# Second attention of a two-layer network: the root of the normalisations on GpSimd, x normalised by ScalarE, attention weights scaled by VectorE

**Profile.** How to read it: one execution, slowest core, us unless ns; L and a number is a source line. 1 busy time by engine, 2 the same in 40 slices (tenths; PEclk the granted TensorE clock), 3 DMA queues, 4 the chain that set the end, 5 groups by cost and what they waited for, 6 DMA issues and landing times. The chain is left out here.

```text
span 1602.6 us, 23326 instructions
## 1 busy us (share of the span) xinstructions
PE 1314.2 (82%) x6723; PEld 1018.9 (64%) x6724; DVE 970.1 (61%) x2283; ACT 559.8 (35%) x1086; POOL 393.9 (25%) x570
## 2 busy tenths in 40 slices
PE   6999997249999999775678888878888826999996
PEld 3455455226666666433567777767777725999996
DVE  4574654732222222144989898989898864666663
ACT  2333321002112112122444444444444314567553
POOL 2110100012222222303233232323232203333321
PEclk9999998569999999887899989999899957999998
DMA  5000001832212222001001111111110134344300
GB/s 151 3 1 27 26 0 50 291 125 61 64 60 61 62 65 56 23 0 35 14 28 41 43 41 44 41 43 39 43 33 30 50 142 151 111 154 135 101 19 6
DMA packets 71621, 99.03 MB, mean 62 GB/s; under 512 B 13781, under 2 KB 58453, under 8 KB 71161
## 3 DMA queue, kind: packets, MB, share of 16 engines
q1 hardware_dynamic: 59065, 65.71, 12.3%
q0 software_dynamic: 11648, 32.14, 6.6%
q10 hardware_dynamic: 832, 0.26, 0.1%
HBM read 67.74 MB, written 31.46 MB: 62 GB/s over the span
## 5 line engine op out<-in xcount | busy, mean ns | idle before, releaser
L1545 PE MATMUL a_y_ps<-a_vwo,a1m_eT 128*128 128x256 f32 (+1 forms) x640 | 143.4, 379 | 0.0
L1037 PE MATMUL e_h_ps<-e_w,e_xT 128*128 x288 | 132.7, 604 | 0.9 <-ACT e_xT L1067 0.9
L1051 PE MATMUL e_y_ps<-e_w,e_hT 128*128 x576 | 133.4, 385 | 0.0
L1073 ACT ACTIVATE e_hT<-e_hT_ps 128x512 f32<-128x512 f32 x72 | 43.4, 603 | 249.6 <-PE e_hT_ps L1029 249.5
L1545 PEld LDWEIGHTS a_y_ps<-a_vwo,a1m_eT 128*128 128x128 f32 x640 | 119.2, 190 | 14.8
L1103 DVE TENSOR_TENSOR e_y<-e_y_ps,e_b_b 128x256 f32<-128x256 f32 x72 | 30.5, 424 | 143.7 <-PE e_y_ps L1051 143.7
L1051 PEld LDWEIGHTS e_y_ps<-e_w,e_hT 128*128 128x128 f32 x576 | 106.6, 190 | 15.2
L1097 DVE TENSOR_TENSOR e_h<-e_h_ps,e_b_b 128x512 f32<-128x512 f32 x72 | 49.8, 691 | 98.7 <-PE e_h_ps L1037 98.7
L1444 POOL TENSOR_TENSOR a1m_e_n<-a1m_e,a1m_rsum 128x616 f32<-128x616 f32 (+2 forms) x96 | 82.2, 884 | 90.9 <-DVE a1m_rsum L1714 88.7
L1964 PE MATMUL e_y_ps<-e_w_hi,e_hT_hi 128*128 128x256 f32 x320 | 92.5, 289 | 12.8 <-DVE e_hT_lo L2095 12.8
L1634 ACT ACTIVATE a1m_e<-a_space 128x1232 f32<-128x1232 f32 x32 | 39.4, 1231 | 164.9 <-DVE a_space L1771 164.9
(11 more groups left out here) (274 smaller groups left out, 3252.8 us busy)
## 6 DMA issues: line engine op xcount, KB each, us to landing
x_sb<-in_L_ffn_w_dram SPq DMA_DIRECT2D x16, 1024.0 KB
y_scratch<-e_y SPq DMA_DIRECT2D x72, 128.0 KB, 1.8
xn_scratch<-a0m_xn SPq DMA_DIRECT2D x4, 1024.0 KB, 4.5
e_w<-in_L_ffn_W_dram SPq DMA_DIRECT2D x2, 2048.0 KB, 10.2
e_w<-in_L_ffn_W_dram SPq DMA_DIRECT2D x4, 1024.0 KB, 14.8
xm_scratch<-a1m_xn SPq DMA_DIRECT2D x32, 128.0 KB, 1.7
xm_scratch<-x_sb SPq DMA_DIRECT2D x32, 128.0 KB, 1.8
out_dram<-x_sb SPq DMA_DIRECT2D x32, 128.0 KB, 1.8
```

Source lines behind the costliest of these rows:

```text
L1037: last = pe.matmul(h_ps[:, b, :], xT[:, b, k * P:(k + 1) * P], w1[:, k, es[b], :], start=(k == 0), stop=(k == KC - 1))
L1051: last = pe.matmul(y_ps[:, b, 0:D], hT[:, b, j * P:(j + 1) * P], w2[:, j, es[b], :], start=(j == 0), stop=(j == HC - 1))
L1545: last = pe.matmul(y_ps[:, t % 2, 0:D], eT[:, j, :], vwo[:, n, j, :], start=(j == 0), stop=(j == JT - 1))
```

**Old kernel.**

- median of 3 runs: 1602.69 us (1601.41 to 1608.66)
- profiled execution: its own time: 1604.31 us
- its span: 1602.6 us
- TensorE busy in the span: 1314.2 us (82%)
- VectorE busy: 970.1 us (61%)
- ScalarE busy: 559.8 us (35%)
- GpSimd busy: 393.9 us (25%)
- mean granted TensorE clock: 0.909 of full speed

**Reference program.**

```python
def layernorm(x, g, b):
    mu = jnp.mean(x, axis=-1, keepdims=True)
    var = jnp.var(x, axis=-1, keepdims=True)
    return (x - mu) * jax.lax.rsqrt(var + EPS) * g + b
...
q = (hidden_states @ Wq).reshape(B, N, NH, HD).transpose(0, 2, 1, 3)
q = layernorm(q, q_gamma, q_beta)
...
scores = jnp.einsum('bhnd,bhmd->bhnm', q, k) * scale
attn = jax.nn.softmax(scores, axis=-1)
out = jnp.einsum('bhnm,bhmd->bhnd', attn, v)
...
x = x + _L0_ffn_ref(_layernorm(x, axis=-1), ...)
x = x + _L1_xattn_ref(_layernorm(x, axis=-1), ctx_1024, ...)
x = x + _L1_ffn_ref(_layernorm(x, axis=-1), ...)
```

**Modification.** All inside the second attention:

- The 18 inverse roots of a slot are one power (exponent -0.5) on GpSimd; GpSimd also forms the shift -mean * root.
- The moments of x come from the aggregate of the batch-norm statistics; the mean square of the queries comes from squares that ScalarE scales.
- x is normalised, both times, by ScalarE (scale and bias of an activation) ahead of the exponentials.
- The attention weights are scaled by VectorE, at the start of its slot, right behind the sum and reciprocal, which also move there.
- The product that normalises the queries goes to the end of VectorE's slot, behind the maximum and the subtraction.
- The copies of gather indices are left out, and the loop over rows is written out on every engine.

TensorE's program per slot is the same. The core of the diff:

```diff
 GpSimd
-                def normalize(n, t):
-                    ...
-                        pool.tensor_tensor(to, e[:, :, a, s0:s1],
-                                           scale[:, :, a:a + 1].to_broadcast([P, G, s1 - s0]), ALU.mult
-                                           ).then_inc(en_ready, 1)
+                def roots(n, k):
+
+                    b = k % 2
+                    wait(pool, var_ready, n, k, 1, ROOTS)
+
+                    if has(n, k + 3):
+                        wait(pool, xn_ready, n, k + 3)
+                    wait(pool, xn2_ready, n, k - 4)
+                    pool.tensor_tensor(rstd[:, b, :], var[:, b, :], power[:], ALU.pow).then_inc(rstd_ready, 1)
+                    wait(pool, rstd_ready, n, k, 1, ROOTS)
+                    pool.tensor_tensor(mean_r[:, b, :], moment[:, b, 0, 0:2], rstd[:, b, 0:2], ALU.mult
+                                       ).then_inc(mean_scaled, 1)
+                    wait(pool, mean_scaled, n, k, 1, ROOTS)
+                    pool.tensor_tensor(shift[:, b, :], zeros[:], mean_r[:, b, :], ALU.subtract).then_inc(shift_ready, 1)
...
-                    if has(n, k + 1):
-                        normalize(n, k + 1)
-
-                program(pool, slot)
+                    if has(n, k + 5) or has(n, k - 2) or has(n, k + 3):
+                        roots(n, k)
...
 ScalarE
+                def write(n, k, t, j, rows, ready):
+                    wait(act, shift_ready, n, k, 1, ROOTS)
+                    act.activation(rows[:, t % 2, :], x_sb[:, TB * n + t, :], ACT.Identity,
+                                   bias=shift[:, k % 2, j:j + 1], scale=rstd[:, k % 2, j:j + 1]).then_inc(ready, 1)
...
                     if has(n, k - 3):
                         take_x2(n, k - 3)
+                    if has(n, k + 5):
+
+                        wait(act, full["xT"], n, k + 3)
+                        write(n, k, k + 5, 0, xn, xn_ready)
+                    if has(n, k - 2):
+                        ...
+                        write(n, k, k - 2, 1, xn2, xn2_ready)
                     if has(n, k + 2):
                         exponentials(n, k + 2)
 VectorE
+                    if has(n, k + 1):
+                        t = k + 1
+
+                        wait(dve, e_ready, n, t)
+                        wait(dve, en_ready, n, t - 2, 3, 3)
+                        chain.link(dve.tensor_reduce(rsum[:, t % 2, :], e_sb[:, t % 2, :].rearrange("p (h s) -> p h s", s=S),
+                                                     AX.X, ALU.add))
+                        dve.reciprocal(rsum[:, t % 2, :], rsum[:, t % 2, :]).then_inc(rsum_ready, 1)
+                        normalize(n, t)
                     if enters:
                         t = k + 5
                         for j in range(K0):
...
-                    if enters or leaves:
-                        dve.wait_ge(chain.sem, chain.base + chain.n)
-                        m0, v0, m1, v1 = (stats[:, :, c] for c in (1, 2, 4, 5))
-                        ...
+                    if enters or leaves or queries:
+                        wait(dve, rstd_ready, n, k - 2, 1, ROOTS)
+                        wait(dve, mean_scaled, n, k - 2, 1, ROOTS)
                     if queries:
                         t = k + 3
                         wait(dve, sq_ready, n, t)
...
+                    if enters or leaves:
+                        dve.wait_ge(chain.sem, chain.base + chain.n)
+                        for j in range(2):
+                            if (enters, leaves)[j]:
+                                chain.step(dve.bn_aggr(moment[:, b, :, j], stats[:, j, :]))
                     if enters or leaves or queries:
                         dve.wait_ge(chain.sem, chain.base + chain.n)
-                        rsqrt(dve, chain, rstd[:], var[:], tmp[:])
-                    if enters:
-                        ...
-                        dve.tensor_scalar(xn[:, t % 2, :], x_sb[:, TB * n + t, :], mv[:, 0, 0:1], rstd[:, 0:1],
-                                          ALU.subtract, ALU.mult).then_inc(xn_ready, 1)
-                    if queries:
-                        ...
-                    if leaves:
-                        ...
-                        dve.tensor_scalar(xn2[:, t % 2, :], x_sb[:, TB * n + t, :], mv[:, 1, 0:1], rstd[:, 1:2],
-                                          ALU.subtract, ALU.mult).then_inc(xn2_ready, 1)
+                        dve.tensor_scalar(var[:, b, :], moment[:, b, 1, :], EPS, None, ALU.add).then_inc(var_ready, 1)
                     if has(n, k + 2):
                         t = k + 2
                         wait(dve, s_done, n, t)
...
+                    if queries:
+                        t = k + 3
+
+                        wait(dve, rstd_ready, n, k, 1, ROOTS)
+                        ...
+                        dve.tensor_tensor(qn[:, t % 2, :].rearrange("p (h d) -> p h d", d=HD),
+                                          q_sb[:, t % 2, :].rearrange("p (h d) -> p h d", d=HD),
+                                          rstd[:, b, 2:VN].rearrange("p (h a) -> p h a", a=1).to_broadcast([P, HEADS, HD]),
+                                          ALU.mult).then_inc(qn_ready, 1)
```

More of the change, by code:

```diff
@@ L1342, in attention_1 @@
             YR = 4
-            index = sb3("index", [P, YR, K0], I32)
             yg = sb3("yg", [P, YR, K0, D])
-            stats, mv, tmp2, var2 = sb3("stats", [P, 2, 6]), sb3("mv", [P, 2, 2]), sb3("tmp2", [P, 2]), sb3("var2", [P, 2])
             VN = 2 + HEADS
-            var, rstd, tmp = sb3("var", [P, VN]), sb3("rstd", [P, VN]), sb3("tmp", [P, VN])
+            stats, moment = sb3("stats", [P, 2, 6]), sb3("moment", [P, 2, 2, VN])
+            var, rstd, power = sb3("var", [P, 2, VN]), sb3("rstd", [P, 2, VN]), sb3("power", [P, VN])
+            mean_r, shift, zeros = sb3("mean_r", [P, 2, 2]), sb3("shift", [P, 2, 2]), sb3("zeros", [P, 2])
             xn, xn2 = sb3("xn", [P, 2, D]), sb3("xn2", [P, 2, D])
@@ L1361, in attention_1 @@
             y_ps = c2.enter_context(nc.psum_tensor("a1_y_ps", [P, 2, 512], F32))
-            index_ready, combined, xn_ready, qn_ready, xn2_ready = (
-                sem3(s) for s in ("index_ready", "combined", "xn_ready", "qn_ready", "xn2_ready"))
+            combined, xn_ready, qn_ready, xn2_ready = (
+                sem3(s) for s in ("combined", "xn_ready", "qn_ready", "xn2_ready"))
             s_done, max_ready, s_taken, e_ready, rsum_ready, en_ready = (
@@ L1366, in attention_1 @@
             xT_hi_ready, y_done, y_taken = (sem3(s) for s in ("xT_hi_ready", "y_done", "y_taken"))
+            var_ready, rstd_ready, mean_scaled, shift_ready, root_consts = (
+                sem3(s) for s in ("var_ready", "rstd_ready", "mean_scaled", "shift_ready", "root_consts"))
             x_added, x_out, sq_ready, e_pads = (sem3(s) for s in ("x_added", "x_out", "sq_ready", "e_pads"))
@@ L1379, in attention_1 @@
             AHEAD, BEHIND = 6, 4
+            ROOTS = 6
             def has(n, k):
@@ L1404, in take, with program @@
                 return work[:, bank_of(kind, u), :]
-            def program(eng, slot, chain=None, per_row=0):
+            def program(slot):
                 for k in range(TB - AHEAD, TB):
                     slot(-1, k)
[L1410 to L1414, removed]
+                for n in range(NB):
                     for k in range(TB):
                         slot(n, k)
[L1417 to L1420, removed]
                 for k in range(BEHIND):
@@ L1450, in slot @@
                         t = k + AHEAD
-                        if isinstance(n, int) and TB * n + t == 0:
-                            copy_index(0, 0)
+                        i = TB * n + t
                         wait(pool, combined, n, t - YR)
-                        wait(pool, index_ready, n, t, K0, K0)
                         alone(pool, passed)
@@ L1458, in slot @@
                             pool.indirect_dma_start(yg[:, t % YR, j, :], None, y0_dram,
-                                                    bass.IndirectOffsetOnAxis(ap=index[:, t % YR, j:j + 1], axis=0)
+                                                    bass.IndirectOffsetOnAxis(ap=r0.slot[j][:, i:i + 1], axis=0)
                                                     ).then_inc(gathered[t % YR], 16)
[L1461 to L1465, removed]
                     if has(n, k - 1):
@@ L1471, in slot @@
                                            ).then_inc(x_added, 1)
-                    if has(n, k + 1):
-                        normalize(n, k + 1)
-                program(pool, slot)
+                    if has(n, k + 5) or has(n, k - 2) or has(n, k + 3):
+                        roots(n, k)
+                pool.memset(power[:], -0.5).then_inc(root_consts, 1)
+                pool.memset(zeros[:], 0.0).then_inc(root_consts, 1)
+                pool.wait_ge(root_consts, 2)
+                program(slot)
             @block.sync
@@ L1489, in slot @@
```

(72 more changed lines are left out.)

**After the run.** Slower: a run takes 3.0% more time than it did.

The changed kernel took 1652.39 us (median of 4 runs, 1650.41 to 1652.93) against 1603.87 us before (4 runs, 1601.41 to 1608.66): a ratio of 1.0297, 95% interval 1.0270 to 1.0323. It is slower, and outside the range that was forecast.

What follows compares the result with a forecast made beforehand. VectorE set the pace before; a loop through TensorE and VectorE, 15.5 to 17.2 us a tile against 15.87, would bind. Steady tiles +5, filling and draining about -10, unrolled loop about -5: -10 us, so 1593 us, range 1568 to 1614.

Steps and rivals of the forecast that it cites:

- the bound changes: Second attention: VectorE's savings, some 6 us dropped and about 2 added per tile, hardly reach the end; a TensorE-VectorE loop takes over.
- VectorE's part of the loop: From the maximum to the end of xT_lo: 4.5 us plus qn product 1.15, sum and reciprocal 1.65, scaling 1.45, giving 8.75.
- TensorE's part: From the end of xT_lo to the end of the scores: 6.7 to 8.4 us as the clock varies, likelier the lower half.
- the steady tiles: Some 28 tiles at 15.5 to 17.2 us against 15.87: -10 to +37 us in all, taken as +5.
- filling and draining: At both ends of the second attention's pipeline, the shorter root should save about 10 us.
- the 5 us forecast for the unrolled loop: Writing out the loop over rows should save about 5 us.
- The strongest way to the other side: TensorE's clock stays low in most tiles, or GpSimd's additions delay VectorE's scaling: about 17 us a tile, near 1615 us; slower 0.18.
- The other condition named with it: GpSimd's additions hold up VectorE's scaling of the weights: about 17 us a tile, near 1615 us.

**Why the prediction was wrong.**

The prediction was 1593 us (1568 to 1614), slightly faster; the kernel took 1652.39.

**The main cause, as measured.** The change puts VectorE's sum, reciprocal and scaling of the attention weights between the scores of one tile and xT_lo of the next (the low part of the split x), and TensorE starts the next scores only behind xT_lo. These 3.3 us, with ScalarE's exponentials ahead of them, lie in a loop through both engines, which sets the time of a tile: 8.40 us on TensorE and 8.93 on VectorE. With these operations alone moved back into the time in which VectorE waits for the scores, the kernel took 1521.36 us, 131 us less than the changed kernel and 5% less than before; a tile went from 17.33 to 12.69 us, 3.1 us less in VectorE's part and 1.6 in TensorE's, whose wait for xT_lo fell to 0.41 us and whose clock was 1.00 behind it.

**Right: the bound changes.** The prediction said that the 4 us of work a tile saved on VectorE would not reach the end, as the loop from xT_lo over the scores back to xT_lo takes over. It does: VectorE lost 129 us of work, 4.0 for each of 32 tiles, and now waits 6.12 us a tile for the scores. But the loop did not close near the old length: it took 17.33 us, against 15.87.

**Nearly right: VectorE's part of the loop.** It was put at 8.75 us and measured 8.93. One of its terms was the wrong operation: the sum counted the product for qn, 1.15 us, but the exponentials on ScalarE take its place in time: the sum starts 1.30 us behind the subtraction. With that product alone moved out of the loop, the kernel took 1655.86 us, no less than with it.

**Wrong, the step that failed: TensorE's part.** The prediction gave 6.7 to 8.4 us and took the lower half, "because a shorter gap on TensorE should keep its clock higher", and so +5 us for the steady tiles. The gap got longer: over the 24 tiles of the stretch from 800 to 1280 us in which TensorE waited for xT_lo it came to 61.5 us before and 82.7 after (groups by shape, before and after; behind the bar busy us, mean ns, then idle us and what ended them).

```profile
L1557 PE MATMUL a_work<-a_gate_w,a1m_x2T 128*128 128x8 f32 x120 | 19.0, 267 | 62.0 <-DVE a1m_xT_lo L1697 61.5 <-ACT a1m_x2T L1623 0.5
```

```profile
L1539 PE MATMUL a_work<-a_gate_w,a1m_x2T 128*128 128x8 f32 x96 | 16.5, 280 | 82.7 <-DVE a1m_xT_lo L1720 82.7
```

By the timeline, 11 of these waits before were of 3.5 to 3.9 us, with 8.3 to 10.0 us for TensorE's part behind each; 13 were of 0.45 to 2.33 us, and the part took 6.8 us behind ten of them and 8.4 behind three. After, 23 of the 24 were of 3.48 or 3.49 us and one of 2.57, and the part took 8.3 us or more behind each. The prediction's own terms gave a gap of that size: behind the scores TensorE has 5.6 us of other work in both kernels, and of the 8.75 us put down for VectorE that leaves about 3 in which TensorE waits.

Behind the wait of 3.49 us the granted clock was 0.63 over the first half of TensorE's part, against 0.96 and 1.00 later, and the part took 8.40 us, the upper end. The steady tiles cost +36.3 us instead of +5, at the top of the prediction's -10 to +37. With 24 idle transposes put into that wait and nothing else, the clock stayed at 1.00, the part took 6.83 us and the kernel 1605.64 us: the lower clock is worth 47 us of the changed kernel, and without it the steady tiles came to 8.9 us less than before, the low end of that range. Before, the same low clock cost little: with the clock at 0.59 over the first part of a tile there, the scores ended at 1023.67 us and VectorE took them up at 1025.87, busy until then with moments and roots. The change turned that slack of 2.2 us into a wait of VectorE on TensorE.

The Trainium skill, "TensorE: Matmul & The Clock Gate", Part 1, "What's actually happening", says of the clock that "the default state is throttled, and activity releases the throttle". The trace agrees: work of no use in the wait, and only that, took the clock from 0.63 to 1.00 behind it.

**Wrong in sign: filling and draining.** Forecast 10 us less, measured +4.4 for filling (from the first addition of gathered rows to the first maximum of scores) and +7.9 for draining (from the last maximum to the router). The 11 steps of the old root took about 2.3 us on VectorE. The power takes 3.25 us on GpSimd, in program order with everything else there, and x then goes through two more small operations and ScalarE. The last normalisation of the stage, from the timeline of before and then of after:

```profile
1279.47 0.43 DVE L1706 BATCH_NORM_STATS2 a1m_stats<-x_sb 128x6 f32<-128x256 f32 x1 [0.72 <-POOL x_sb L1470]
...
1283.14 0.41 DVE L1756 TENSOR_SCALAR a1m_xn<-x_sb,a1m_mv,a1m_rstd 128x256 f32<-128x256 f32 x1
```

```profile
1322.29 3.23 POOL L1427 TENSOR_TENSOR a1m_rstd<-a1m_var,a1m_power 128x18 f32<-128x18 f32 x1
1322.47 0.43 DVE L1729 BATCH_NORM_STATS2 a1m_stats<-x_sb 128x6 f32<-128x256 f32 x1 [7.53 <-POOL x_sb L1449]
...
1326.01 3.21 POOL L1427 TENSOR_TENSOR a1m_rstd<-a1m_var,a1m_power 128x18 f32<-128x18 f32 x1
...
1329.89 0.60 ACT L1593 ACTIVATE a1m_xn<-x_sb,a1m_shift,a1m_rstd 128x256 f32<-128x256 f32 x1 [1.96 <-POOL a1m_shift L1432]
```

From the start of the statistics to the start of the normalisation it took 3.67 us before and 7.42 after: the last power waits for the power of the slot before it. With a second power that nobody reads the kernel took 1682.82 us, 30 us more, while a steady tile stayed at 17.3 us: what a power adds is paid at the ends. With the sum and the scaling moved back, filling and draining still took 10.1 us more than before, so their place explains at most 2.2 of the 12.3 us. How much would vanish without the power was not run.

**Not told apart:** the 5 us forecast for the unrolled loop. No run isolates them; whatever it gave lies inside the differences above. Of the 58.6 us between the forecast of -10 and the measured +48.6, the steady tiles make 31.3, the ends 22.3 and the gain put down for the unrolled loop 5.

**The strongest way to the other side was the one that came:** the clock stays low in most tiles, "about 17 us a tile". Its time, 1615 us, was too low: its own terms give about 1619, and the measured tile gives more, as 17.33 less 15.87 us over the 28 tiles that the prediction counted is 41 us, which together with 12 us at the ends comes to about 1656. The other condition named with it, that GpSimd's additions hold up the scaling, did not come: the scaling took 1.58 us, where 1.45 had been estimated, and in the tile read GpSimd's addition had ended 0.29 us before it.

**What to carry to other kernels.**

An operation taken off a full engine is worth what the next loop leaves: follow the waits once around through all engines, and see which operations stand inside the loop and which stand in a wait. Here 3.3 us of work cost nothing inside a wait and was paid in every tile ahead of the operation that releases another engine, so the place in the program order mattered more than the 4 us of work saved. Where TensorE comes out of a wait, take its part of the loop from rows behind a wait of that length, and work out the wait from the terms of the loop itself.

**What the runs showed that was not expected.**

GpSimd and VectorE hold each other up even with tiny operations. In the kernel before, VectorE's square of two numbers per partition took 0.16 us while the pipeline filled, and 1.12 us as a mean of the steady part, where GpSimd's scaling of the weights starts just ahead of it (at 1017.74 and 1017.76 us in one tile; a row of the timeline, then one of the groups by shape):

```profile
748.30 0.16 DVE L1721 TENSOR_TENSOR a1m_var<-a1m_tmp 128x2 f32<-128x2 f32 x1
```

```profile
L1721 DVE TENSOR_TENSOR a1m_var<-a1m_tmp 128x2 f32<-128x2 f32 x32 | 35.9, 1123 | 1.1
```

The other way round, GpSimd's product of two numbers took 1.23 us in place of 0.20 when VectorE's product for qn had started 0.05 us ahead of it, in the kernel with that product moved ahead of the maximum. The Trainium skill, "SBUF — State Buffer", section "Who interferes with whom", calls the ports that the two share an exclusive lock: who comes second waits for the whole instruction. The traces agree: the operation that each waited for, GpSimd's scaling of 616 columns and VectorE's product for qn, took 1.23 us itself.

A power of 128x18 on GpSimd takes 3.25 us, where a product of 128x2 takes 0.20.
